# Graph recommender on one core: permutation one-hots with the unit's four columns innermost, and a ranking split in two

### What does this kernel compute?

```python
h = emb; acc = emb
for _ in range(2):
    h = segment_sum(adj_val[:, None] * h[adj_col], adj_row, num_segments=N)
    acc = acc + h
graph = acc / 3
combined = graph[items] + item_features[items]
seq = take_along_axis(combined, alias_inputs[..., None], axis=1)
hs = sum(seq * mask, 1) / sum(mask, 1)
nh = tanh(concat([pos, seq], -1) @ w_1)
nh = sigmoid(nh @ glu1_w.T + glu1_b + (hs @ glu2_w.T)[:, None, :])
sess = sum(nh @ w_2 * mask * seq, 1)
scores = 12 * l2norm(sess) @ l2norm(graph).T
```

### What was edited?

The one-hots of a unit are stored with its four columns innermost, in 16 bits like the per-edge numbers that scale them (these were 32-bit). The tile one-hots of the four columns are made in one comparison with a stored ramp (`iota_v`), where four comparisons with a scalar made them. The product with the high part of the index moves from ScalarE (chunk 0: GpSimd) to VectorE. TensorE reads the one-hots with a step of four elements. The ranking is split: VectorE masks the running counts and TensorE sums them, while ScalarE scales the bins' one-hots by the bins' bases; for chunk k+2 the first part stands before the last four turns of chunk k and the rest behind them. In a turn, the bins' offsets are loaded for two turns at once and ahead, the wait for the fourth addition at the turn's end goes, and no one-hots are made past the end of a chunk.

```diff
-        lo, hi, v1, v2, v3, qf, tf, t0, t1, pk = (view(CPAD, [CPAD], F32 if n < 7 else I32) for n in range(10))
+        v1, v2, v3, t0, t1, pk = (view(CPAD, [CPAD], F32 if n < 3 else I32) for n in range(6))
+        lo, hi, qf, tf = (view(CPAD // 2, [CPAD], dt) for dt in (F16, F16, BF16, BF16))
...
-        oht = view(PR * PW * CAPMAX // 2, [PR, PW, CAPMAX], BF16)
-        ohq = view(PR * PW * P // 2, [PR, PW, P], BF16)
-        ohi = view(PR * PW * 2 * P // 2, [PR, PW, 2 * P], F16)
-        ohv = view(PR * PW * 3 * P // 2, [PR, PW, 3 * P], BF16)
+        oht = view(PR * PW * CAPMAX // 2, [PR, CAPMAX, PW], BF16)
+        ohq = view(PR * PW * P // 2, [PR, P, PW], BF16)
+        ohi = view(PR * PW * 2 * P // 2, [PR, 2 * P, PW], F16)
+        ohv = view(PR * PW * 3 * P // 2, [PR, 3 * P, PW], BF16)
...
             for q in range(rounds * TURN, QUADS[k]):
+                if q == QUADS[k] - KEEP and k + 2 < K:
+                    rank_first(k + 2)
                 apply_turn(k, 0, q)
+            if k + 2 < K:
+                rank_rest(k + 2)
...
@@ GpSimd, chunk 0
-                pool.wait_ge(s_pd, i * PR + h + 1)
-                for dst, v in ((ohi[e, h, :, P:2 * P], hi), (ohv[e, h, :, 0:P], v1)):
-                    pool.tensor_tensor(dst, ohq[e, h], v[e, at].unsqueeze(2).to_broadcast([EP, PW, P]),
-                                       ALU.mult).then_inc(s_pp, 1)
+                pool.wait_ge(s_q, i * PR + h + 1)
+                pool.tensor_tensor(ohv[e, h, 0:P, :], ohq[e, h], v1[e, at].unsqueeze(1).to_broadcast([EP, P, PW]),
+                                   ALU.mult).then_inc(s_pp, 1)
...
@@ VectorE, ranking
+                for g in range(NB // BG):
+                    at = slice(g * BG * c, (g + 1) * BG * c)
+                    dve.tensor_tensor(seen[e, at], seen[e, at], oh[e, at], ALU.mult).then_inc(s_pick, 1)
...
-                        dve.scalar_tensor_tensor(out=picked[e, u, 0:c],
-                                                 in0=seen2[:, b, :].rearrange("p a c -> p (a c)"), scalar=base[e, b],
-                                                 in1=oh2[:, b, :].rearrange("p a c -> p (a c)"),
-                                                 op0=ALU.add, op1=ALU.mult).then_inc(s_pick, 1)
...
@@ VectorE, make_unit
-                def each(v):
-                    return v[e, at].unsqueeze(2).to_broadcast([EP, PW, P])
-                dve.tensor_tensor(ohq[e, n], iota_q[e, :].unsqueeze(1).to_broadcast([EP, PW, P]), each(qf),
-                                  ALU.is_equal).then_inc(s_q, 1)
-                for u in range(PW):
-                    dve.tensor_scalar(oht[e, n, u, 0:cap], iota_t[e, 0:cap], tf[e, bass.ds(at0 + u, 1)], None,
-                                      ALU.is_equal)
+                def each(v, m=P):
+                    return v[e, at].unsqueeze(1).to_broadcast([EP, m, PW])
+                dve.tensor_tensor(ohq[e, n], iota_q[e], each(qf), ALU.is_equal).then_inc(s_q, 1)
+                dve.tensor_tensor(oht[e, n, 0:cap, :], iota_v[e, 0:cap, :], each(tf, cap), ALU.is_equal)
                 dve.wait_ge(s_q, made)
-                dve.tensor_tensor(ohi[e, n, :, 0:P], ohq[e, n], each(lo), ALU.mult).then_inc(s_pd, 1)
+                dve.tensor_tensor(ohi[e, n, 0:P, :], ohq[e, n], each(lo), ALU.mult)
+                dve.tensor_tensor(ohi[e, n, P:2 * P, :], ohq[e, n], each(hi), ALU.mult).then_inc(s_pd, 1)
...
@@ VectorE, apply_turn
-                dve.load(regs[h % 2], tab[0:1, bass.ds(t, W)])
-                offs = [dve.snap(r, min_val=0, max_val=(NB - 1) * R) for r in regs[h % 2]]
+                offs = [dve.snap(r, min_val=0, max_val=(NB - 1) * R)
+                        for r in bins[h // 2 % 2][n * W:n * W + W]]
...
-                    last = make_hot(t + 2 * W + u, n, u)
-                last.then_inc(s_hot, 1)
-                dve.wait_ge(s_acc, 1 + done + i * W + h * W + W)
-                dve.sem_inc(s_add, 1)
+                    if n and u == 1 and ahead:
+                        load_bins(t + W, h // 2 + 1)
+                    if ahead:
+                        last = make_hot(t + 2 * W + u, n, u)
+                if ahead:
+                    last.then_inc(s_hot, 1)
...
@@ TensorE
+                for b in range(NB):
+                    if b % BG == 0:
+                        pe.wait_ge(s_pick, k * (NB // BG) + b // BG + 1)
+                    pe.matmul(dst, ident_b[e, e], seen2[:, b, :], start=False, stop=False, skip_group_check=True)
...
-                    o = oht[0:EP, n, u, 0:cap]
+                    o = oht[0:EP, n, 0:cap, u]
                     for m in range(2):
-                        pe.matmul(ps_idx[:, 0:cap], ohi[0:EP, n, u, m * P:m * P + P], o,
+                        pe.matmul(ps_idx[:, 0:cap], ohi[0:EP, n, m * P:m * P + P, u], o,
                                   start=False, stop=False, skip_group_check=True)
...
@@ ScalarE
+                        act.activation(picked[e, u, 0:c], oh2[:, b, :].rearrange("p a c -> p (a c)"), ACT.Copy,
+                                       scale=base[e, b]).then_inc(s_based, 1)
...
-                    if k:
-                        act.activation(ohi[e, n, u, P:2 * P], ohq[e, n, u, :], ACT.Copy, scale=hi[e, at])
...
-                        ins = act.activation(ohv[e, n, u, m * P:m * P + P], ohq[e, n, u, :], ACT.Copy,
+                        ins = act.activation(ohv[e, n, m * P:m * P + P, u], ohq[e, n, :, u], ACT.Copy,
                                              scale=v[e, at])
```

More of the change, by code:

```diff
@@ L61 @@
 MIX = 20
+KEEP = 4
 GROUPS = [-(-t // W) for t in TG]
@@ L94, in sem @@
             return ctx.enter_context(nc.semaphore(name))
-        WORDS = 47456
+        WORDS = 46048
         arena = sb("arena", [P, WORDS], F32)
@@ L140, in build @@
         top[0] = max(top[0], cnt_at + CMAX * NB // 2 + BG * CMAX)
-        ids_at = low + ACCW
+        kept_at, kept = low + ACCW, (2 * ST + 2) * L
+        ids_at = kept_at + kept
         top[0] = max(top[0], ids_at + 7 * ST * L)
@@ L150, in build @@
         hot = view(2 * W * R, [2, W, R], F32)
-        mask = view(ST * L, [ST, L], F32)
-        idx_f = view((ST + 2) * L, [ST + 2, L], F32)
-        kept = top[0] - (2 * ST + 2) * L
         total = view(ACCW, [ACCW], F32, at=low)
-        seq = [view(L * D, [L, D], F32, at=a) for a in (0, low + ACCW)]
+        mask = view(ST * L, [ST, L], F32, at=kept_at)
+        idx_f = view((ST + 2) * L, [ST + 2, L], F32, at=kept_at + ST * L)
+        seq = [view(L * D, [L, D], F32, at=a) for a in (0, ids_at)]
         stage = view(2 * OG * OBW, [2, OG * OBW], F32, at=L * D)
@@ L160, in build @@
         wrap, items_f, alias_f, scrap = (view(ST * L, [ST, L], F32, at=ids_at + n * ST * L) for n in range(3, 7))
-        top[0] = low + ACCW + L * D
+        layers = top[0]
+        top[0] = ids_at + L * D
         nh = view(L * P, [L * P], F32)
@@ L175, in build @@
         beta = view(L, [L], F32)
-        assert top[0] <= kept, (top[0], kept)
+        assert max(top[0], layers) <= WORDS
         tiles_i = sb("tiles_i", [P, NB], I32)
@@ L200, in build @@
         ss, root, rsc = sb("ss", [P, 2], F32), sb("root", [P, 2], F32), sb("rsc", [P, 2], F32)
-        iota_q = sb("iota_q", [P, P], BF16)
+        iota_q = sb("iota_q", [P, P, PW], BF16)
+        ident_b = sb("ident_b", [P, P], BF16)
         iota_t = sb("iota_t", [P, CAPMAX], BF16)
+        iota_v = sb("iota_v", [P, CAPMAX, PW], BF16)
         iota_r = sb("iota_r", [P, R], F32)
@@ L226, in build @@
         s_pick = sem("ranks_picked")
+        s_base = sem("bin_bases_made")
+        s_based = sem("bases_picked")
         s_pickf = sem("picks_summed")
@@ L244, in build @@
         s_mm = sem("tile_products")
-        s_add = sem("halves_added")
         s_acc = sem("tiles_added")
@@ L392, in one @@
                             perm_turn(k + 1, i * MIX, u)
-            loop(eng, rounds, one)
+            loop(eng, rounds - 1, one)
+            one(rounds - 1)
             if k + 1 < K:
@@ L532, in _ @@
                         ).then_inc(s_seq[par][l // GL], 16)
-        CONSTS, CLEARED = 13, 4
+        CONSTS, CLEARED, ADDED = 9, 4, 9
         @block.vector
@@ L569, in prep, with rank_first @@
                 dve.sem_inc(s_prep, 1)
-            def rank(k):
+            def rank_first(k):
                 c, e = CHUNKS[k], slice(0, EP)
                 oh2, seen2 = (v[e, 0:NB * c].rearrange("p (b c) -> p b c", c=c) for v in (oh, seen))
[L575 to L581, removed]
+                prep(k)
+                for b in range(NB):
+                    ins = dve.tensor_scalar(oh2[:, b, :], binb[e, 0:c], iota_r[e, b:b + 1], None, ALU.is_equal)
+                ins.then_inc(s_oh, 1)
+                dve.wait_ge(s_oh, k + 1)
                 link(dve.tensor_tensor_scan(seen[e, 0:NB * c], ones_f[e, 0:1].to_broadcast([EP, NB * c]),
@@ L598, in rank @@
                 link(dve.tensor_tensor(base[e, :], base[e, :], upto[e, :], ALU.add))
+                dve.sem_inc(s_base, 1)
```

(116 more changed lines are left out.)

18 lines of the change are left out of this document (7 added, 11 removed).

### Where does the old version spend its time?

One profiled execution on the slowest core, in us unless ns is written; L12 is line 12 of the kernel. 1 busy time (PEld: TensorE's weight loads), 2 busy tenths in 40 slices (PEclk: granted clock), 3 DMA queues, 4 the chain that ended last, 5 costly groups with the idle time before them and its releaser, 6 DMA issues.

```text
span 4849.4 us, 89364 instructions
## 1 busy us (share of the span) xinstructions
PE 3210.6 (66%) x20286; PEld 2623.2 (54%) x20287; DVE 3612.7 (74%) x10549; ACT 1626.1 (34%) x5249; POOL 2926.4 (60%) x2894
## 2 busy tenths in 40 slices
PE   3747874887488658865545565665555554577888
PEld 2536763776377547755544565555555554344444
DVE  8998988897899798876566676676766757355655
ACT  1636960993199139900000000000000002444543
POOL 2664667276537635676647757757677672774650
PEclk9989997998799879998778787887988977888989
DMA  0001111011101101123133212212122122798993
GB/s 8 0 12 30 46 44 39 14 47 45 28 24 46 47 13 35 44 69 87 46 103 82 53 41 53 52 42 52 47 52 53 47 52 71 50 84 113 132 124 137
DMA packets 150457, 262.72 MB, mean 54 GB/s; under 512 B 48559, under 2 KB 101086, under 8 KB 145086
## 3 DMA queue, kind: packets, MB, share of 16 engines
q0 software_dynamic: 88000, 180.40, 21.8%
q1 hardware_dynamic: 62206, 79.56, 4.6%
HBM read 195.73 MB, written 64.05 MB: 54 GB/s over the span
## 4 chain that ended last, share of the span: by engine, by line
issue 25%; DVE 18%; PE 16%; POOL 14%; ACT 14%; DMA 7%; DVEq 5%; ACTq 0%; SPq 0%; POOLq 0%
POOL arena L513 12%; ACT arena L1164 10%; PE ps_app L1034 9%; DMA scores<-arena 5%; DVE arena L720 5%; DVE arena L693 3%; ACT arena L1160 3%; DVE arena L583 3%; POOL arena L529 2%; PE ps_rank L973 2%; DVE arena L653 2%; PE ps_app L1074 2%; DVEq L712 2%; DVEq L693 1%; DMA arena<-h_rows,arena 1%
## 5 line engine op out<-in xcount | busy, mean ns | idle before, releaser
L1034 PE MATMUL ps_app<-arena 128*128 x11520 | 1721.7, 312 | 926.0 <-DVE arena L693 458.0
L1034 PEld LDWEIGHTS ps_app<-arena 128*128 128x128 f32 x11520 | 1604.6, 223 | 1037.0 <-issue 1030.7
L720 DVE TENSOR_TENSOR arena<-arena,ps_app 128x256 f32 x2880 | 1187.7, 412 | 820.9 <-PE ps_app L1034 653.3
L513 POOL DMA_INDIRECT arena<-in_emb,arena x1175 | 1264.3, 1076 | 831.3 <-PE ps_app L1034 479.8
L513 POOL DMA_INDIRECT arena<-h_rows,arena x1175 | 1116.2, 950 | 512.9 <-issue 341.6
L693 DVE TENSOR_SCALAR arena<-iota_r,arena 128x256 f32<-128x256 f32 x2928 | 1204.2, 412 | 0.6 <-DVE arena L763 0.2
L1164 ACT ACTIVATE arena<-arena 125x128 bf16<-125x128 bf16 x3360 | 1086.5, 394 | 154.9 <-DVE arena L657 154.9
L1187 ACT ACTIVATE arena<-arena 128x128 f32 x70 | 20.6, 296 | 2037.6 <-ACTq L1180 2036.2
L997 PE MATMUL ps_val<-arena 125*128 125x288 bf16 x3600 | 667.6, 296 | 0.0
L994 PE MATMUL ps_idx<-arena 125*128 125x288 bf16 x2400 | 512.9, 297 | 211.1 <-ACT arena L1164 211.1
L1160 ACT ACTIVATE arena<-arena 125x128 f16<-125x128 bf16 x960 | 378.9, 395 | 620.0 <-DVE arena L657 620.0
(11 more groups left out here) (178 smaller groups left out, 2087.4 us busy)
## 6 DMA issues: line engine op xcount, KB each, us to landing
scores<-arena SPq DMA_DIRECT2D x32, 1280.0 KB, 10.1
arena<-in_emb,arena POOLq DMA_INDIRECT x1175
arena<-h_rows,arena POOLq DMA_INDIRECT x1175
scores<-arena SPq DMA_DIRECT2D x8, 1130.5 KB, 18.8
arena<-combined_rows,idx POOLq DMA_INDIRECT x400, 11.9
h_rows<-arena SPq DMA_DIRECT2D x1, 6272.0 KB, 23.9
combined_rows<-arena SPq DMA_DIRECT2D x7, 896.0 KB, 8.6
arena<-in_emb SPq DMA_DIRECT2D x6, 896.0 KB
```

Of the source, the lines that this page charges most:

```text
L513: pool.indirect_dma_start(out=gath[:, at:at + D], out_offset=None, in_=table[:, :], in_offset=bass.IndirectOffsetOnAxis(ap=idx_s[:, TG0[k] ...
L720: ins = dve.tensor_tensor(part, part, ps_app[n][:, u, :], ALU.add)
L1034: ins = pe.matmul(ps_app[b][:, u, r * P:r * P + P], hot[:, b, u, r * P:r * P + P], gath[:, bass.ds(offs[u], D)], start=True, stop=True)
```

### How long did it take before?

| | |
|---|---|
| median of three runs | 4858.02 us (4848.07 to 4860.58) |
| the profiled execution's own time | 4851.12 us |
| its span | 4849.4 us |
| VectorE busy | 3612.7 us (74%) |
| TensorE busy, matmuls | 3210.6 us (66%) |
| GpSimd busy | 2926.4 us (60%) |
| ScalarE busy | 1626.1 us (34%) |
| mean granted TensorE clock | 0.864 |

### What was predicted before the run?

ScalarE was taken to pace merged stretches, VectorE chunk 0's permutation and GpSimd the second layer. Gains of 104 + 45 + 42 + 25 + 40 - 6 = 250 us took 4858 to 4608; predicted 4610 us, within 4480 to 4800.

### Faster or slower?

Run time went up by 9.0%.

The changed kernel takes 5296.59 us in the median of four runs (5283.14 to 5302.01), the kernel before 4857.23: a ratio of 1.0904, 95% interval 1.0877 to 1.093. It is slower by about 440 us.

The account below looks back on a forecast made before the run.

Parts of the forecast that it names:

- TensorE's 250 becomes the limit: Merged stretches, 402 to 690 us: VectorE falls to about 230 us, TensorE's 250 limits; 262 taken, 104 less over four chunks.
- chunk 0: Chunk 0's permutation, 97 to 310 us, VectorE busy throughout: from 3.6 us per unit to about 2.8, worth 45 us.
- The way to the slower side: TensorE's operands four elements apart stream at half pace: about 150 us in each of four chunks, near 5250; slower 0.21.
- VectorE's unit: Permutation unit on VectorE: packed 16-bit operands let two-operand instructions run at twice the pace, 1.6 us against 2.0.
- VectorE's busy time in a merged stretch: 402 to 690 us: VectorE, busy 258.72 of 288 us, falls to about 230 us.
- ScalarE's: 402 to 690 us: a quarter of ScalarE's scalings moves to VectorE, taking ScalarE from 280 to 210 us.
- the whole sum: All terms over the kernel: 104 + 45 + 42 + 25 + 40 - 6 = 250 us gained, ending at 4608 us.
- The second layer: Second layer, bound by GpSimd (1116.2 us busy plus 341.6 of issue, out of 1629): 40 us taken from it.
- From the last chunk's sorting to the first layer's store: The last chunk becomes bound by its gathers and gains about 25 us.
- three tails of turns alone: Where only tiles are added (690 to 780 us): without end waits, 14 us less per chunk for three chunks, 42.
- the reordered ranking: The ranking trades a longer VectorE part for overlap: 6 us lost.

### Why was the prediction wrong?

**The main cause.** TensorE streams the tile one-hots past weights that were loaded beforehand. The change makes it read that stream with a step of four 16-bit elements (8 bytes), and at that step a matmul of 288 columns takes about twice as long: the five matmuls of an edge column take 1.29 us from start to start where they took 0.61. TensorE's busy time in a merged stretch (a chunk applied while the next one is permuted) goes from 250.64 to 388.33 us, and TensorE becomes the only limit there (388.33 of 390 us). With the streamed one-hots put back to contiguous (and made by four comparisons with a scalar again) and all else of the change kept, the matmul went from 437 to 287 ns and the kernel took 4524.46 us, 6.3% faster than the kernel before in the same session (4830.88). With that step alone put into the kernel before (and VectorE's writes that go with it), the matmul took 435 ns and the kernel 5368.09 us. With the weights put back to contiguous and the stream left stepped, the matmul stayed at 435 ns, so the weights are not the cause; that kernel took 5686.07 us, because VectorE then wrote the weights with a step and became the limit. Why the chip streams at half pace at 8 bytes and not at 4 is not shown.

**The step that failed** was "TensorE's 250 becomes the limit". TensorE did become the limit, but the sum took its 250 us from the kernel before and left them as they were, though the diff changes how TensorE reads each of its operands. 262 us were forecast for a merged stretch and 390 measured; about 168 for chunk 0, and TensorE alone was busy for 302.61 of a window of 303. The way to the slower side was named and priced with this very mechanism (150 us in each of four chunks; measured 390 us a stretch where that gives 250 + 150), but held for the unlikely one, with nothing in the profile to show that a stepped stream runs at full pace. That its 5250 us came so near the measured 5296.59 is in part luck: the prediction's own 4608 us and four times 150 make 5208, and chunk 0, which lost 91 us, was not counted in it. A term that carries the forecast and has no row is worth more doubt than a chance of 0.21.

The Trainium skill, "Advanced Engine Details and Errata", section "SBUF Cachelines", says that lines are 16 bytes long and that two hits on a line are needed for full performance. By that rule a step of 8 bytes, with two reads in each line, would cost nothing; the measurement differs (1.29 against 0.62 us for five matmuls) and decides. With the one-hots interleaved in pairs, a step of 4 bytes, a matmul took 295 ns, near the contiguous 287.

**What was right.** VectorE's unit was forecast to fall from 2.0 to 1.6 us through packed 16-bit operands; it takes 1.7, and a comparison of 512 elements went from 0.69 to 0.42 us. The Trainium skill, "VectorE: DVE Perf Modes", section "What auto-detection actually checks", gives the condition, all tensors 16-bit with neighbouring elements; the trace agrees. VectorE's busy time in a merged stretch was forecast as 230 us and measured 233.75. ScalarE's was forecast as 210 and measured 229.43: a quarter of its scalings went, but each of the others took 319 ns of busy time where it was 292 (229.43 us for 720, 280.12 for 960). They are now written four elements apart; whether that is the reason was not tried.

**The sizes of the rest** can be read in the kernel whose streamed one-hots alone were put back to contiguous, since there no stepped stream hides them. It took 306 us less than the kernel before in the same session (4524.46 against 4830.88), where the whole sum forecast 250: once TensorE's term is as it was taken to be, the gain is somewhat larger than forecast. Its parts, read against the profile of the kernel before, are rough by the 26 us between the sessions. A merged stretch takes 255 us (262 forecast), and chunk 0 is sorted 64 us earlier (45 forecast). The second layer takes 61 us less (40 forecast); in the changed kernel itself it takes 59 us less. From the last chunk's sorting to the first layer's store it is 15 us less (25 forecast). Of the three tails of turns alone, forecast to give 14 us each, little is seen: from the end of chunk 1's sorting to the ranking's next running sum the time went from 108.1 to 87.2 us, but four turns and a start of 2.7 us have moved behind that mark. A turn has 8 instructions on VectorE and took 3.3 us in the changed kernel's tail (151 instructions in a window of 63 us), so those account for about 16 us and about 5 are left as gain. The 6 us that the reordered ranking was to lose were not read apart.

**What stays open.** With the one-hots interleaved in pairs, a step of 4 bytes, the kernel took 4703.02 us and not 4524.46, though its matmuls ran at 295 ns. The gathers' instructions were longer there (1405 against 1048 ns in like stretches), and the rows show a gather held until a run of two-tensor VectorE instructions ended. The changed kernel has these long gathers too (1281 ns against 1018 in a merged stretch), but TensorE was the limit there. The step of four with scalar comparisons did not have them (1060 ns over the first layer, 1076 in the kernel before), which speaks for the comparison's form as their cause. What they cost in time was not tried by itself.

### What carries over to other kernels?

A layout that lets VectorE pack its 16-bit elements also sets the step at which TensorE streams; look at both sides, and at the stream first, since it is read once per product (five times per one-hot here) while VectorE writes it once. In this kernel weights could lie four elements apart without slowing the matmuls (0.62 us for five; a weight load took 116 ns in place of 101, beside the matmuls), and the streamed operand could not. Here that says: interleave what is loaded as weights, and leave what is streamed contiguous; pairs kept the pace of the matmuls, but the kernel with them was 179 us slower than the contiguous one. Where a third engine is close behind the two that pace a stretch (here 280.12, 258.72 and 250.64 us busy of 288), price what the change does to the third one before anything else.

### What did the runs show of the hardware?

The stepped stream does not follow TensorE's clock. Windows of the changed kernel at the start of chunk 0 and inside it, with a granted clock of 0.50 (1.2 GHz) and then 1.00 (2.4 GHz):

```profile
97.00:101.00 4.00, 3.61 (x15) 1.79 (x16) 4.00 (x6) 4.00 (x14) 2.70 (x2) 0.50 0.03 6
200.00:206.00 6.00, 6.00 (x25) 2.68 (x23) 2.61 (x4) 2.70 (x8) 1.39 (x1) 1.00 0.00 0
```

TensorE's timeline of the changed kernel in these two windows, the value products of successive edge columns; a column is five matmuls.

```profile
97.88 0.95 PE L1021 MATMUL ps_val<-arena 125*128 125x288 bf16 x3
...
99.17 0.96 PE L1021 MATMUL ps_val<-arena 125*128 125x288 bf16 x3
```

```profile
201.14 0.95 PE L1021 MATMUL ps_val<-arena 125*128 125x288 bf16 x3
...
202.43 0.96 PE L1021 MATMUL ps_val<-arena 125*128 125x288 bf16 x3
```

And of the changed kernel with its stream put back to contiguous, at the same two places and the same granted clocks (0.50 and 1.00):

```profile
97.92 0.92 PE L1024 MATMUL ps_val<-arena 125*128 125x288 bf16 x3
...
99.12 0.92 PE L1024 MATMUL ps_val<-arena 125*128 125x288 bf16 x3
```

```profile
200.16 0.53 PE L1024 MATMUL ps_val<-arena 125*128 125x288 bf16 x3
...
200.78 0.53 PE L1024 MATMUL ps_val<-arena 125*128 125x288 bf16 x3
```

Stepped, a column takes 1.29 us at either clock (97.88 to 99.17, 201.14 to 202.43). Contiguous, it takes 1.20 us in the first place and 0.62 in the second. TensorE stood idle for 4.86 us before the first of these columns in the changed kernel, and for 4.87 us in the other.

A gather's instruction on GpSimd can be held for several VectorE instructions in a row: 3.78 us against the usual 0.94. The Trainium skill, "SBUF — State Buffer", section "Who interferes with whom", says that a VectorE instruction with two SBUF inputs contends with a GpSimd instruction that reads SBUF. The rows agree, and show the wait lasting over the whole run and not over one instruction: that gather ended 0.82 us after the tenth of ten such instructions. In the first layer of the changed kernel, 156 of 1175 gathers took over 1.5 us, in the kernel before 6; no gather in either that met no 16-bit two-tensor VectorE instruction took over 1.22 us.

VectorE's write of a two-tensor product with neighbours 512 bytes apart took 2.7 us for 512 elements (weights put back, one run), against 0.42 us packed.
